# The layer with the 16-wide window: relative positions in four column tiles, the row copies on ScalarE's queue, the division on VectorE

### What does this kernel compute?

```python
# per image and head; d = 48, W = 16, N = W * W = 256 tokens
attn  = einsum('bhnd,bhmd->bhnm', q * scale, k)
r_q   = q.reshape(b, heads, W, W, d)
rel_h = einsum('bhpqd,pkd->bhpqk', r_q, rel_pos_h[idx])   # idx[p, k] = p - k + W - 1
rel_w = einsum('bhpqd,qkd->bhpqk', r_q, rel_pos_w[idx])
attn  = attn.reshape(b, heads, W, W, W, W) + rel_h[..., :, None] + rel_w[..., None, :]
attn  = softmax(attn.reshape(b, heads, N, N), axis=-1)
out   = attn @ v          # then the output projection, a layer norm and the MLP
```

### Which lines change?

It acts on layer 1 alone. The two position steps of a chunk become one step, rel, for two chunks: its matmuls write four tiles of 32 partitions of one PSUM bank, going round them (axis h of the first chunk, axis h of the second, axis w of the first, axis w of the second). The number of position matmuls stays. The copies out of PSUM (L909, L1061) then take 64 rows at a time, so there are 12 of each in this layer instead of 24. The raw q is kept in two buffers, the second in the place of the last output group. A head's position rows come out of two places, so its copies into QA and KA are 8 instead of 6. The order of the steps is new: values and first maxima alternate, the position step comes before the k of its pair, and a head's copies are queued right after the scores that free its place. The copy of the maxima's row goes from SyncE's queue to ScalarE's, two steps after its maxT. The division of the ten half groups goes from GpSimd (L829) to VectorE, behind the transpose of the inverse. The diff, cut to its core (counters and the same code for the other layers left out):

```diff
@@ -86,7 +86,7 @@
         self.max_row = 126
         self.rows = 128
         self.depth = (self.rows,) * self.tiles
-        self.aug_dmas = 3 if self.tiles == 1 else 6
+        self.aug_dmas = 3 if self.tiles == 1 else 8
         self.score_banks, self.unit_banks = ((2, 3, 4), (5,)) if self.tiles == 1 else ((2, 3), (4, 5))
         self.units = 6 if self.pads else 4
...
@@ -303,28 +303,28 @@
 def whole_attention(L):
-    out = []
-    upfront = L.tiles
-    out += first_chunk(L, L.per_chunk)
-
-    units = [unit for c in range(1, L.chunks) for unit in chunk_units(c)]
-    beside = [(*unit, 2 + k % 2) for k, unit in enumerate(units[:4 * L.tiles])]
-    units = units[4 * L.tiles:]
-    out += beside[:2 * L.tiles]
-    out += [("max", 0, k, 0) for k in range(4)] + [("max", 1, 0, 0), ("maxT", 0, 0, 0)]
-    out += [("max", 1, k, 0) for k in range(1, 4)] + [beside[2 * L.tiles], ("maxT", 1, 0, 0)]
-    out += beside[2 * L.tiles + 1:]
-    if L.tiles == 2:
-        out += [("aug", h, 0, 0) for h in range(L.per_chunk, 2 * L.per_chunk)]
-    waiting = list(range(upfront * L.per_chunk, HEADS))
-    ready, scored = upfront * L.per_chunk, 0
-
-    def lay_out_heads():
-        while waiting and waiting[0] < ready and waiting[0] - L.ring < scored:
-            out.append(("aug", waiting.pop(0), 0, 0))
-
-
-
+    def unit(kind, c):
+        return [(kind, c, u) for u in range(2)]
+
+
+    out = [("q", 0, 0, 4), ("k", 0, 0, 5), ("turn", 0, 1, 2)]
+    rest = [("q", 0, 1), ("k", 0, 1), *unit("q", 1), *unit("rel", 0), *unit("k", 1)]
+    out += [(*one, k % 4) for k, one in enumerate(rest)]
+    out += [("aug", h, 0, 0) for h in range(2)]
+
+    tiles = [("v", t, 0, 4 + 2 * (t % 2)) for t in range(L.vtiles)]
+    out += tiles[:4]
+    out += [("aug", h, 0, 0) for h in range(2, 4)]
+    for j in range(8):
+        out.append(("max", j // 4, j % 4, 0))
+        if j % 2:
+            out.append(tiles[4 + j // 2])
+        if j == 5:
+            out.append(("maxT", 0, 0, 0))
+    out.append(("maxT", 1, 0, 0))
+
+    beside = {0: unit("q", 2) + unit("k", 2) + unit("q", 3) + unit("rel", 1) + unit("k", 3),
+              2: unit("q", 4), 4: unit("k", 4) + unit("q", 5) + unit("rel", 2), 6: unit("k", 5)}
     finished = []
     for h in range(0, HEADS, 2):
         main = [("scores", a, k, 0) for a in (h, h + 1) for k in range(L.units)]
@@ -333,24 +333,16 @@
         if h + 2 < HEADS:
             maxima = [("max", a, k, 0) for a in (h + 2, h + 3) for k in range(4)] + [("maxT", h + 3, 0, 0)]
             maxima.insert(5, ("maxT", h + 2, 0, 0))
-        mine, units = units[:L.per_pair], units[L.per_pair:]
-        extra = [(*unit, L.unit_banks[k % len(L.unit_banks)]) for k, unit in enumerate(mine)]
-
-        first = L.tiles - 1 if h else 4
+        extra = [(*one, L.unit_banks[k % len(L.unit_banks)]) for k, one in enumerate(beside.get(h, []))]
+
+        first = 1 if h else 4
         fill = extra[:first] + spread(maxima[:6], extra[first:]) + maxima[6:]
         for k, part in enumerate(finished):
             fill.insert(min(1 + 3 * k, len(fill)), part)
         for step, filled in alternate(main, fill):
-            if not filled:
-                out.append(step)
-                if step[0] == "scores" and step[2] == L.units - 1:
-                    scored = step[1] + 1
-                    lay_out_heads()
-            else:
-                out.append(step)
-                if step[0] == "rw" and step[2] == 1:
-                    ready = (step[1] + 1) * L.per_chunk
-                    lay_out_heads()
+            out.append(step)
+            if not filled and step[0] == "scores" and step[2] == L.units - 1 and step[1] + L.ring < HEADS:
+                out.append(("aug", step[1] + L.ring, 0, 0))
         if (h + 2) % L.per_group == 0:
             g = h // L.per_group
             if g < L.groups - 1:
@@ -362,8 +354,19 @@
             finished = []
         if h == HEADS - 2:
             out.append(("weights", 0, 0, 0))
-    out += finished
-    assert not units and not waiting
+    return out + finished
+
+
+def with_rows(steps, lag):
+
+    out, waiting = [], []
+    for step in steps:
+        while waiting and (len(out) - waiting[0][1] > lag or step[:3] == ("scores", waiting[0][0], 0)):
+            out.append(("rows", waiting.pop(0)[0], 0, 0))
+        out.append(step)
+        if step[0] == "maxT":
+            waiting.append((step[1], len(out)))
+    assert not waiting
     return out
@@ -374,7 +377,7 @@
     if n == 0:
         out += [("ln", 0, 0, 0), ("turn", 0, 0, 0), ("ln", 0, 1, 0)]
-    out += windowed_attention(L) if L.pads else whole_attention(L)
+    out += windowed_attention(L) if L.pads else with_rows(whole_attention(L), 2)
     out += [("proj", t, 0, t) for t in range(6)]
     out += [("proj", t, 1, t) for t in range(4)] + [("ln", 1, 0, 0)] + [("proj", t, 0, t) for t in (6, 7)]
...
@@ -460,7 +463,8 @@
             m["KC"], m["QM"] = m["PT"][0:L.rows - L.rel_row, 0, 0:L.keys], m["PT"][0:L.max_row - L.mask_row, 1, 0:NT]
             m["BV"] = sb(attn, f"BV{n}", [L.pc, HEADS, L.slot])
         else:
-            m["q"] = sb(attn, f"QD{n}", [CK, NT])[:, :]
+
+            m["q"] = (sb(attn, f"QD{n}", [CK, NT])[:, :], m["OT"][0:CK, L.groups - 1, :])
             m["k"] = sb(attn, f"KD{n}", [CK, NT])[:, :]
             m["PT"] = sb(attn, f"PT{n}", [128, 2, 2, NT])
             m["KC"] = sb(attn, f"KC{n}", [L.rows - L.rel_row, TOK])[:, :]
...
@@ -600,12 +613,13 @@
     def rel_views(L, m, step, u, bank, low):
         axis, rows = int(step == "rw"), L.per_chunk * L.win
-        if L.tiles == 2:
-            p = slice(axis * rows, (axis + 1) * rows)
-            tile, part = image(m["REL"][p, low, :]), slice(8 * u, 8 * u + 8)
-            if step == "rh":
-                return [(tile[:, :, part, :], PS[p, bank, :].rearrange("r (y b x) -> r b y x", b=NB, y=8))]
-            return [(tile[:, :, :, part], PS[p, bank, :].rearrange("r (x b y) -> r b y x", b=NB, x=8))]
+        if step == "rel":
+
+            h, w, part = slice(0, 2 * rows), slice(2 * rows, 4 * rows), slice(8 * u, 8 * u + 8)
+            return [(image(m["REL"][h, low, :])[:, :, part, :],
+                     PS[h, bank, :].rearrange("r (y b x) -> r b y x", b=NB, y=8)),
+                    (image(m["REL"][w, low, :])[:, :, :, part],
+                     PS[w, bank, :].rearrange("r (x b y) -> r b y x", b=NB, x=8))]
         inner, right, bottom = by_window(m["REL"][:, low, axis, :])
         if step == "rh":
             src = PS[0:rows, bank, :].rearrange("r (y b x) -> r b y x", b=NB, y=8)
@@ -702,27 +716,28 @@
                     moves = [(m["KA"][0:2 * hd, 0, s, :], twice), (m["KA"][0:hd, end, s, :], m["KHL"][mine, 1, :])]
                 for dst, src in moves:
                     sp.dma_start(raw(dst), raw(src)).then_inc(aug_in[s].sem, 16)
-                sp.wait_ge(*rh_done.at(n, 2 * c + 1))
-                sp.wait_ge(*rw_done.at(n, 2 * c + 1))
                 if end == 0:
+                    sp.wait_ge(*rh_done.at(n, 2 * c + 1))
+                    sp.wait_ge(*rw_done.at(n, 2 * c + 1))
                     moves = [(m["QA"][L.rel_row:L.mask_row, 0, s, :],
                               m["REL"][i::L.per_chunk, :, :, :].rearrange("r a b t -> r (a b) t"))]
                 else:
-                    moves = [(m["QA"][2 * hd:2 * hd + 2 * L.win, 0, s, :], m["REL"][i::L.per_chunk, 0, :]),
-                             (m["QA"][L.rel_row:L.mask_row, 1, s, :], m["REL"][i::L.per_chunk, 1, :])]
+                    sp.wait_ge(*rel_done.at(n, 2 * (c // 2) + 1))
+                    moves = []
+                    for tile, row in ((0, 2 * hd), (1, L.rel_row)):
+                        for axis in range(2):
+                            first = (2 * axis + c % 2) * 2 * L.win + i
+                            moves.append((m["QA"][row + axis * L.win:row + (axis + 1) * L.win, tile, s, :],
+                                          m["REL"][first:first + 2 * L.win - 1:L.per_chunk, tile, :]))
                 for dst, src in moves:
                     sp.dma_start(raw(dst), raw(src)).then_inc(aug_in[s].sem, 16)
-            elif step == "maxT":
+            elif step == "maxT" and L.pads:
                 s, p = h % L.ring, h % 2
-                row = m["QA"][L.max_row:L.rows, L.tiles - 1, s, :]
+                row = m["QA"][L.max_row:L.rows, 0, s, :]
                 sp.wait_ge(*maxT_done.at(n, h))
-                if L.pads:
-                    moves = [(row[:, 0:FIRST_EDGE], m["NR"][0:4 * NB, p, 0:HALF_IN]),
-                             (row[:, FIRST_EDGE:], m["NR"][4 * NB:, p, :])]
-                else:
-                    moves = [(row, m["NR"][:, p, :])]
-                for dst, src in moves:
+                for dst, src in ((row[:, 0:FIRST_EDGE], m["NR"][0:4 * NB, p, 0:HALF_IN]),
+                                 (row[:, FIRST_EDGE:], m["NR"][4 * NB:, p, :])):
                     sp.dma_start(raw(dst), raw(src)).then_inc(max_row_in[p].sem, 16)
```

(95 more changed lines are left out.)

### What did one profiled run look like?

How to read it: one execution, slowest core, us unless ns; L and a number is a source line. 1 busy time by engine, 2 the same in 40 slices (tenths; PEclk the granted TensorE clock), 3 DMA queues, 4 the chain that set the end, 5 groups by cost and what they waited for, 6 DMA issues and landing times.

```text
span 653.4 us, 9891 instructions
## 1 busy us (share of the span) xinstructions
PE 576.5 (88%) x3704; PEld 421.9 (65%) x3704; DVE 300.6 (46%) x824; ACT 220.0 (34%) x437; POOL 119.5 (18%) x179
## 2 busy tenths in 40 slices
PE   7987977989989899899897998989878787899997
PEld 5747765846657666566566694766567665655776
DVE  3767685431224514354434543135586752700133
ACT  4215555241340241434232505143145544232120
POOL 6103011030040403415050207011030101210021
PEclk9997878879989997999997999997997785899999
DMA  5980550543026086043718205400823432200001
GB/s 165 217 186 4 124 117 11 155 97 85 18 75 133 4 176 163 15 104 76 156 24 179 85 18 127 101 18 27 175 45 83 98 69 75 61 1 0 1 1 48
DMA packets 21829, 54.13 MB, mean 83 GB/s; under 512 B 4642, under 2 KB 10522, under 8 KB 21686
## 3 DMA queue, kind: packets, MB, share of 16 engines
q1 hardware_dynamic: 21782, 53.50, 35.5%
HBM read 10.94 MB, written 0.79 MB: 18 GB/s over the span
## 4 chain that ended last, share of the span: by engine, by line
PE 64%; DVE 14%; DMA 8%; SPq 7%; issue 4%; ACT 3%; DVEq 0%; ACTq 0%
PE PS L1178 62%; DMA QA<-REL 4%; DVE NM L1074 4%; DMA QA<-NR 3%; SPq L704 2%; SPq L714 2%; PE PS L1194 2%; SPq L696 2%; DVE REL L1061 1%; ACT REL L909 1%; DVE OT L1111 1%; DVE HL L1087 1%; DVE OT L1109 1%; ACT HT L950 1%; DVE QHL L1042 1%
## 5 line engine op out<-in xcount | busy, mean ns | idle before, releaser
L1074 DVE TENSOR_REDUCE NM<-PS 98x2 f32<-98x392 f32 (+2 forms) x192 | 105.5, 569 | 86.7 <-PE PS L1178 84.8
L1178 PE MATMUL PS<-KA,QA 126*98 126x196 f32 (+3 forms) x432 | 99.6, 330 | 28.5 <-DVE NM L1074 17.0
L929 ACT ACTIVATE PT<-PS 98x392 f32<-98x392 f32 (+2 forms) x192 | 93.6, 520 | 78.1 <-PE PS L1178 74.8
L1178 PE MATMUL PS<-QA,KA 128*98 128x196 f32 (+2 forms) x480 | 99.9, 324 | 9.0 <-ACT PT L929 4.5
L1178 PEld LDWEIGHTS PS<-KA,QA 126*98 126x98 f32 (+3 forms) x432 | 67.9, 201 | 53.6 <-DVE NM L1074 28.2
L1178 PEld LDWEIGHTS PS<-QA,KA 128*98 128x98 f32 (+2 forms) x480 | 77.2, 209 | 21.3 <-issue 7.5
L1178 PE MATMUL PS<-XT,W 96*128 96x512 f32 x144 | 70.0, 643 | 3.4 <-issue 3.4
L1178 PE MATMUL PS<-XT,WQKV 96*96 96x512 f32 x128 | 62.9, 623 | 5.3 <-issue 4.2
L1178 PE MATMUL PS<-PT,V 128*32 128x196 f32 (+2 forms) x672 | 55.1, 376 | 0.0
L1178 PEld LDWEIGHTS PS<-XT,W 96*128 96x128 f32 x144 | 28.9, 205 | 37.6 <-issue 36.9
L1178 PE MATMUL PS<-W,HT 128*128 128x192 f32 x288 | 48.7, 328 | 4.7 <-ACT HT L950 4.7
(11 more groups left out here) (96 smaller groups left out, 669.2 us busy)
## 6 DMA issues: line engine op xcount, KB each, us to landing
QA<-QHL SPq DMA_DIRECT2D x36, 192.0 KB
KA<-KHL SPq DMA_DIRECT2D x24, 228.0 KB
QA<-REL SPq DMA_DIRECT2D x24, 224.0 KB
QA<-QHL SPq DMA_DIRECT2D x12, 384.0 KB
KA<-KHL SPq DMA_DIRECT2D x12, 384.0 KB
KA<-PT SPq DMA_DIRECT2D x12, 380.0 KB
W<-in_w SPq DMA_DIRECT2D x6, 576.0 KB, 5.1
QA<-REL SPq DMA_DIRECT2D x24, 128.0 KB
```

The source lines that it names most:

```text
L929: nc.scalar.activation(dst, src, ACT.Exp).then_inc(probs_done.sem, 1)
L1074: nc.vector.tensor_reduce(dst, src, AX.X, ALU.max, negate=True).then_inc(max_done.sem, 1)
L1178: return nc.tensor.matmul(dst, lhsT, rhs, start=start, stop=stop, skip_group_check=loose)
```

### How long did it take before?

| what | value |
|---|---|
| time, median of 3 runs (range) | 655.57 us (649.8 to 663.57) |
| the profiled execution, its span | 655.21 us, 653.4 us |
| TensorE matmuls busy, of the span | 576.5 us (88%) |
| VectorE, ScalarE, GpSimd busy | 300.6, 220.0, 119.5 us |
| mean granted TensorE clock | 0.924 of full |
| attention of layer 1 | from about 181 to 375 us |
| L1061, positions' rest on VectorE, all layers | 64 x 479 ns, 28.4 us |
| L909, positions' copy on ScalarE, all layers | 64 x 430 ns, 25.0 us |
| L829, the division on GpSimd, all layers | 18 x 1277 ns, 22.8 us |

### What did the forecast say?

TensorE, busy 174.2 of 194 us in layer 1's attention, was taken to set the pace. From 655.6 us, 21 came off for the position instructions and 3 were added for waits: 637.6, so 638 us, between 629 and 648.

### What happened to the run time?

The kernel now needs 4.6% less time.

| kernel | time, median (range) | ratio to the kernel before, 95% interval |
|---|---|---|
| before | 657.24 us (649.8 to 663.57) | |
| changed | 621.83 us (619.86 to 623.63) | 0.954 [0.9491, 0.9589] |

The change saves 35 us between the medians (30 us by the ratio), where 18 had been forecast. Executions of one kernel here differ by 1 to 2% with the granted clock, and the ratios leave the disturbed ones out.

The account below looks back on a forecast made before the run.

Parts of the forecast that it names:

- TensorE sets the pace in this layer: Layer 1's attention: TensorE is busy 174.2 of 194 us, so what counts is what the four tiles do to it.
- Four tiles bring 81 ns per position instruction down to 26, 21 us in all: Layer 1's 384 position instructions: 31.1 us at 81 ns become 10.0 us at 26 ns, read from layer 0's pv step.
- The other way named: Position matmuls stay at 81 ns, paced by weight loads and strided q reads; about 653 us; within 2% given 0.24.
- The row copies off SyncE's queue are worth up to 3.0 us: Row copies no longer stand behind a head's copies on SyncE's queue; worth up to the 3.0 us TensorE waits for them.
- 3 us are given back to waits for a head's eight copies: Position-row waits, 6.5 us before: eight copies per head and two chunks' positions needed first, so 3 us are added.
- VectorE takes the division without loss, and nothing more: Layer 1: VectorE loses 12 copies and gains ten multiplies, and is not near its limit; counted as small.
- The new order hides reductions of VectorE: Layer 1's start: mixing values and maxima hides some of VectorE's reductions; counted as small, no size given.

### Why was the prediction wrong: the row copy was priced by its own wait?

The outcome has two main causes. The position matmuls in four tiles took TensorE's busy time for them from 35.1 to 11.9 us; that was forecast. The copy of the maxima's row, moved from SyncE's queue to ScalarE's, freed the copies that stood behind it, and that makes the outcome better than forecast. Alone in the kernel before, the move of the row shortened layer 1's attention from 197.1 to 183.8 us and the kernel to 633.0 us beside 654.2 us (ratio 0.9664 [0.9574, 0.9754]). Of the 13.3 us 1.7 fell before the first row, where TensorE's first eight matmuls took 3.65 us instead of 5.34 for the same work, so 11.6 us are the row's. With the division moved as well they took 7.03, and the row's share comes to 11.4. The rest of the change took the attention from 183.8 to 165.8 us: 23.2 us less for the positions, 3.9 us more idle time, 1.2 us more of other busy time, in spite of 3.4 us lost at its start, where the first 16 matmuls took 10.5 us and 7.1 at full clock.

- **TensorE sets the pace in this layer: right for what its matmuls cost.** With the matmuls of the changed kernel ordered tile by tile, its busy time rose by 18.6 us and the attention by 17.5 us; the idle time moved by 1.1 us.
- **Four tiles bring 81 ns per position instruction down to 26, 21 us in all: right, and near in size.** It was read from another layer's matmuls that go round four tiles. The trace shows 30 ns and 23.2 us less busy time. The 21 us counted 31.1 us for the positions before, where they were busy 35.1. Only 15.3 of the 23.2 us come from going round the tiles: in the new order the same instructions tile by tile are busy 27.3 us, 71 ns each, and why that is 7.9 us less than in the old order stays open. The other way named, that weight loads and strided reads hold them at 81 ns whatever the tile, fell. The Trainium skill, in "TensorE: Matmul & The Clock Gate", section "Why this matters for your kernels", states that matmuls whose outputs lie in different groups of 32 partitions run at the same time, and has 2.38 times for three tiles with 512 columns. This trace agrees: four tiles with 64 columns go 4.57 / 1.93 = 2.4 times as fast as the same instructions tile by tile.
- **The row copies off SyncE's queue are worth up to 3.0 us: wrong, and this is the step that failed.** 3.0 us was what TensorE waited for the row itself; that wait hardly changed (2.8 us with the row moved), and the sum had no term for the move. The row was also taken to stand behind a head's copies; in the old order it was the other way round, they stood behind it. In the kernel before SyncE stood at the row's wait until 342.16 us, while a head's q had been ready to be copied since 333.43. The copies of q and k then went out just ahead of the position rows' copies, which landed 5.6 us after their issue on busy DMA engines, and TensorE waited 4.22 us for them. The waits for the position rows, 6.5 us in all, were taken for a price of the position step; with the row moved none of them is left. Measured: 11.6 us in the attention, 8.3 of it idle time, the other 3.3 busy time at a higher granted clock.
- **3 us are given back to waits for a head's eight copies: right by itself, wrong in the sum.** From the kernel with only the row moved to the changed one TensorE's waits for the position rows rise from none to 3.0 us, and its idle time by 3.9. But against the kernel before it falls by 4.3 us, since the row's move took 8.3 us away first.
- **VectorE takes the division without loss, and nothing more: half right.** VectorE does, but the gain was missed. With the division back on GpSimd the changed kernel took 630.0 us (ratio 0.9659 against 0.954), 8 us more: the division stood behind a split of q that waited for copies to land, ScalarE's copy of the next output group behind it, and TensorE was idle for 10.66 us. In the old order the same move brought nothing (ratio 0.9678 with it, 0.9664 without).
- **The new order hides reductions of VectorE: not seen.** TensorE's waits for VectorE in the attention went from 6.6 to 8.1 us. The new order and the shared position steps alone, with the other three parts undone, took 670.9 us, slower than before the change (ratio 1.0275 [1.0197, 1.0353]). It queues a head's copies so early that a row copy on the same queue is issued late: with only the row put back on SyncE's queue the kernel took 656.9 us, TensorE waiting 30.7 us for rows. So the parts don't add up one by one: the row's move is worth 11.6 us in the old order's attention and 34 us (200.2 to 165.8) in the new one's.

The Trainium skill, in "DMA: Bandwidth & Descriptors", section "Rules for kernel authors", says of spreading copies over the engines' queues that it brings no bandwidth and only saves the issuing time of a sequencer. The copy moved here is 8 KB, so no run here tests the bandwidth. On what it saves the measurements say more: besides the 0.67 us for issuing a row copy it saves the time for which the copies behind it stand at its semaphore, 9.5 us for q in the case above (333.43 to 342.96).

What stays open is the share of each part in whole microseconds. Outside the attention of layer 1 the code is the same in all eight kernels, and there the profiled executions took 445.8 us (only the row moved) to 456.3 us (before), with the granted clock. So of the 21 us between the medians with the row moved 11.6 are shown to be the row's; whether the rest is chance or follows from it wasn't tried. For the same reason the gain of going round the tiles is 10 us by the ratios and 17.5 us by two profiles. The old order with four tiles wasn't run. Nor was the row's copy kept on SyncE's queue but behind the head's copies, so the runs show what its place ahead of them costs, and not that it takes another queue to avoid it.

### What carries over to other kernels?

A copy that waits for a late semaphore can cost far more by what stands behind it in its queue than by what its reader waits for it. Before pricing a move between queues, follow the chain of waits back through the queue and compare when each copy's data were ready with when it was issued; give copies that depend on late compute a queue other than that of copies that are ready early. And small matmuls whose weights have few columns (32 here) are ordered round the column tiles, not tile by tile; the pace to expect can be read from matmuls of the same kernel that already do so.

### What did the runs show of the hardware that was not expected?

The two axes of the position matmuls differ in cost. Before the change 16 instructions of axis h, which read 16 neighbouring elements of q at a time, take 1.01 us (333.25 to 334.26), and 16 of axis w, whose elements lie 16 apart, 1.86 us (338.58 to 340.44), both with a granted clock of 1.00 and with weights of the same shape. TensorE's timeline of the kernel before:

```profile
333.25 1.08 PE L1178 MATMUL PS<-QD,RB 96*32 96x64 f32 x16
334.26 0.74 PE L1178 MATMUL PS<-QA,KA 128*128 128x256 f32 x4
...
338.58 1.93 PE L1178 MATMUL PS<-QD,RB 96*32 96x64 f32 x16
340.44 0.28 PE L1271 MATMUL PS<-IDN,HL 128*16 128x128 f32 x1
```

The output tile is not the reason: in the changed kernel ordered tile by tile, the second chunk's axis h goes to the same tile as axis w did before, and is as fast as the first's (10 instructions in 0.51 us, against 13 in 0.70 us). The Trainium skill, in "SBUF — State Buffer", section "Specifications (TRN2)", states that SBUF has lines of 16 bytes and that each cross to a new line pays a penalty. Elements 16 apart are 64 bytes apart, so the trace agrees in sign; no run changes the stride alone. Going round four tiles hides most of it, for h and w together go at 30 ns.

VectorE's multiply for the division takes 0.69 us as a rule, but once 2.64 us, where GpSimd runs a subtraction with operands in SBUF at the same time. The timeline of the changed kernel:

```profile
258.61 2.40 POOL L828 TENSOR_TENSOR QHL<-OT,QHL 96x1024 fp32r<-96x1024 f32 x1
258.92 2.64 DVE L1151 TENSOR_TENSOR OT<-XNOS,OT 128x512 f32<-128x512 f32 x1
```

It ends 0.55 us after GpSimd's. The Trainium skill, in "SBUF — State Buffer", section "Who interferes with whom", states that a VectorE instruction with two inputs in SBUF and a GpSimd one that reads SBUF shut each other out; the trace agrees.

Waits went with a lower clock. In the kernel with the row back on SyncE's queue TensorE was idle for 41.4 us of the attention, and the granted clock was 0.89 of full there against 0.97; it fell to half (1.2 GHz) where the engine stood, as in the wait of 10.02 us that ended at 233.43 us, and was still there when the matmuls began again. With the same matmuls as the changed kernel TensorE was busy 8.5 us longer.
